# Masked-adjacency kernel: x ahead of the adjacency, one statistics pass, remainder on GpSimd, row groups 15, 15, 10

### What does this kernel compute?

```python
# x, h0: (5000, 128) f32; adj: (5000, 5000) f32, mostly zeros; y: one-hot, (5000, 16)
h = relu(layernorm(x, eps=1e-5))                 # no weights
a = adj * (y @ y.T)                              # keep an entry where both labels agree
a = a / max(sum(abs(a), axis=1), 1e-12)
out = x + 0.9 * (a @ h) + 0.1 * h0
```

### Which lines change?

- All of x is loaded ahead of the adjacency; y and its transpose come by ScalarE's queue. The statistics of all 40 blocks are taken at once, before the first mask, where before ten blocks came first and thirty after the first two chunks.
- The remainder's mask moves from VectorE to GpSimd, in two steps. The two small transfers of its labels move from ScalarE's queue to SyncE's, behind the first five adjacency loads.
- In the last group every fourth chunk's sign test is ScalarE's (five in all); GpSimd and TensorE leave these out.
- Of each sign sum, the closing matmul is gone; the last adjacency block of the last group is masked, summed, scaled and stored in two pieces (6 and 4 row blocks). The one-hot test and the flag's reduction move to the end.
- Row groups are 15, 15 and 10 blocks; part 1 of h is made after chunk 1, not 3.

```diff
-    GROUP = [14, 13, 13]
+    GROUP = [15, 15, 10]
...
-    RELU_AT = (-1, 3, 5, 9)
-    STAGES = [slice(0, PART), slice(PART, B)]
+    RELU_AT = (-1, 1, 5, 9)
+
+    PIECES = [(0, 6), (6, GROUP[-1])]
...
     def sign_on_act(g, c):
-        return c == CHUNKS - 1
+        return c == CHUNKS - 1 or (g == NG - 1 and c % 4 == 3)
...
         def _(sp):
-            def load_x(n):
+            for n in range(B // PART):
                 bs = slice(n * PART, (n + 1) * PART)
                 sp.dma_start(x_sb[:, bs, :], x[:, bs, :]).then_inc(x_loaded[n], 16)
-            sp.dma_start(yt_sb.bitcast(F32), y_t[:, :]).then_inc(yt_loaded, 16)
-            load_x(0)
-            sp.dma_start(y_sb[:, :, :], y[:, :, :]).then_inc(y_loaded, 16)
...
+            def store_piece(first, end):
+                b = FIRST[NG - 1]
+                sp.wait_ge(rows_ready, b + end)
+                sp.dma_start(out[:, b + first:b + end, :], out_sb[:, first:end, :]).then_inc(out_stored, 16)
+
+            def spread_remainder_labels():
+                sp.dma_start(rem_adj[:, :], rem[:, :]).then_inc(rem_loaded, 16)
+                sp.wait_ge(labels_narrow, len(label_tiles))
+                sp.dma_start(rem_labels[:, :], label_u8[0:REM, :].rearrange("r (s k) -> r s k", k=RK),
+                             ).then_inc(rem_labels_placed, 16)
+                sp.wait_ge(label_col_ready, 1)
+                sp.dma_start(rem_label_col[:, :],
+                             label_col[0:REM, NB:B].rearrange("r (s k) -> r s k", s=1).to_broadcast([REM, RC // REM, 1]),
+                             ).then_inc(rem_label_placed, 16)
...
                              ).then_inc(a_loaded[slot], 16)
-                if g == 0 and c == 1:
-                    for n in range(1, B // PART):
-                        load_x(n)
-                    sp.dma_start(rem_adj[:, :], rem[:, :]).then_inc(rem_loaded, 16)
+                if q == SLOTS - 1:
+                    spread_remainder_labels()
...
-            def place_remainder():
+            def mask_remainder():
+                pool.wait_ge(rem_loaded, 16)
+                pool.wait_ge(rem_label_placed, 16)
+                nc.gpsimd.tensor_scalar(rem_same[:, :], rem_labels[:, :], rem_label_col[:, 0:1], None,
+                                        ALU.is_equal).then_inc(rem_compared, 1)
+                pool.wait_ge(rem_compared, 1)
+                nc.gpsimd.tensor_tensor(rem_m[:, :], rem_same[:, :], rem_adj[:, :], ALU.mult).then_inc(rem_masked, 1)
...
         def _(act):
+            act.dma_start(yt_sb.bitcast(F32), y_t[:, :]).then_inc(yt_loaded, 16)
+            act.dma_start(y_sb[:, :, :], y[:, :, :]).then_inc(y_loaded, 16)
...
+            def sum_last_block():
+                for n, (first, end) in enumerate(PIECES):
+                    pe.wait_ge(masked, NG * NB + n)
+                    sum_blocks(NG - 1, NB - 1, first, end).then_inc(sums_closed, 1)
...
-            find_variance(0)
+            find_variance()
             find_label_col()
-            keep_labels(0)
-            find_affine(0)
+            find_affine()
+            for g in range(NG):
+                keep_labels(g)
...
-                    if (g, c) == (0, 1):
-                        find_variance(1)
-                    if (g, c) == (0, 2):
-                        find_affine(1)
-                    if (g, c) == (0, 4):
-                        check_one_hot()
-                    if (g, c) == (0, 5):
-                        mask_remainder()
                     if g > 0 and c == 0:
-                        finish_sums(g - 1)
-            finish_sums(NG - 1)
+                        finish_sums(g - 1, 0, GROUP[g - 1])
+
+            dve.wait_ge(out_stored, 16 * (NG - 1))
+            check_one_hot()
+            dve.wait_ge(base_ready, B // PART)
+            for n, (first, end) in enumerate(PIECES):
+                finish_sums(NG - 1 + n, first, end)
+                finish_rows(NG - 1, NG - 1 + n, first, end)
 
             dve.wait_ge(checked, CHECKS + 2)
             wait_own(nc.vector.tensor_scalar(bad_seen[:, :], bad[:, :], 0.0, None, ALU.not_equal))
             nc.vector.reduce_sum(bad_p[:, :], bad_seen[:, :], AX.X).then_inc(bad_ready, 1)
-            finish_rows(NG - 1)
```

More of the change, by code:

```diff
@@ L88, in build_masked_adjacency @@
         rem_labels = sb("rem_labels", [RC, RK], U8)
+        rem_same = sb("rem_same", [RC, RK], BF16)
         rem_m = sb("rem_m", [RC, RK], BF16)
@@ L137, in build_masked_adjacency @@
         relu_ready, h_ready, base_ready = sem("relu_ready"), sem("h_ready"), sem("base_ready")
-        rem_masked, masked = sem("rem_masked"), sem("masked")
+        rem_compared, rem_masked, masked = sem("rem_compared"), sem("rem_masked"), sem("masked")
         neg_made, neg_used = sem("neg_made"), sem("neg_used")
@@ L177, in _ @@
         def _(sp):
-            def load_x(n):
+            for n in range(B // PART):
                 bs = slice(n * PART, (n + 1) * PART)
                 sp.dma_start(x_sb[:, bs, :], x[:, bs, :]).then_inc(x_loaded[n], 16)
-            sp.dma_start(yt_sb.bitcast(F32), y_t[:, :]).then_inc(yt_loaded, 16)
-            load_x(0)
-            sp.dma_start(y_sb[:, :, :], y[:, :, :]).then_inc(y_loaded, 16)
             def store_group(g):
[L187 to L190, removed]
+                sp.wait_ge(out_ready, g + 1)
                 sp.dma_start(out[:, FIRST[g]:FIRST[g] + GROUP[g], :], out_sb[:, 0:GROUP[g], :]).then_inc(out_stored, 16)
+            def store_piece(first, end):
[11 more added lines that the diff above has]
+                             ).then_inc(rem_label_placed, 16)
             for g, c in every:
@@ L204, in _ @@
                              ).then_inc(a_loaded[slot], 16)
-                if g == 0 and c == 1:
-                    for n in range(1, B // PART):
-                        load_x(n)
-                    sp.dma_start(rem_adj[:, :], rem[:, :]).then_inc(rem_loaded, 16)
+                if q == SLOTS - 1:
+                    spread_remainder_labels()
                 if g > 0 and c == 6:
                     store_group(g - 1)
-            store_group(NG - 1)
-            sp.wait_ge(out_stored, 16 * NG)
+            for first, end in PIECES:
+                store_piece(first, end)
+            sp.wait_ge(out_stored, 16 * (NG - 1 + len(PIECES)))
             def general_path():
@@ L262, in base_part @@
                 nc.gpsimd.tensor_tensor(x_sb[:, bs, :], x_sb[:, bs, :], part, ALU.add).then_inc(base_ready, 1)
-            def place_remainder():
+            def mask_remainder():
[5 more added lines that the diff above has]
+                nc.gpsimd.tensor_tensor(rem_m[:, :], rem_same[:, :], rem_adj[:, :], ALU.mult).then_inc(rem_masked, 1)
+                pool.wait_ge(rem_masked, 1)
                 pool.wait_ge(m_rem_cleared, 1)
-                pool.wait_ge(rem_masked, 1)
                 pool.dma_start(m_rem[0:REM, :].rearrange("r (s k) -> r s k", k=RK), rem_m[:, :]).then_inc(rem_placed, 16)
@@ L293, in _ @@
                 if (g, c) == (0, 6):
-                    place_remainder()
+                    mask_remainder()
                 for n in range(B // PART):
@@ L302, in _ @@
         def _(act):
+            act.dma_start(yt_sb.bitcast(F32), y_t[:, :]).then_inc(yt_loaded, 16)
+            act.dma_start(y_sb[:, :, :], y[:, :, :]).then_inc(y_loaded, 16)
             act.wait_ge(bad_cleared, 1)
             nc.scalar.activation(root[:, 0:1], bad[:, 0:1], ACT.Sqrt).then_inc(table_ready, 1)
[L306 to L311, removed]
             for k, (g, i, w) in enumerate(label_tiles):
-                if k == tiles_through[0]:
-                    find_root(0)
                 act.wait_ge(labels_spread, k + 1)
@@ L318, in _ @@
                                      ).then_inc(labels_narrow, 1)
[L320 to L326, removed]
+            act.wait_ge(table_ready, 1)
+            act.wait_ge(var_ready, 1)
+            nc.scalar.activation(root[:, :], var[:, :], ACT.Sqrt).then_inc(root_ready, 1)
             def relu_part(n):
-                act.wait_ge(affine_ready, 1 + (n > 0))
+                act.wait_ge(affine_ready, 1)
                 if n >= 2:
@@ L372, in _ @@
             for g, c in every:
-                if (g, c) == (0, RELU_AT[1]):
-                    find_root(1)
                 check_low_bits(g, c)
@@ L404, in _, with sum_blocks @@
             pe.wait_ge(ones_ready, 2)
-            def sum_block(g, b):
-                q = place[g, b // 2]
+            def sum_blocks(g, b, first, end):
                 at = g * NB + b
[L409 to L412, removed]
+                for k in range(first, end):
                     if b == 0 and g > 0 and k % PER_BANK == 0 and k < GROUP[g - 1]:
@@ L419, in sum_block @@
                                           skip_group_check=True)
-                mm.then_inc(m_used, 1)
+                return mm
+            def sum_block(g, b):
+                if g == 0 and b % PART == 0:
```

(86 more changed lines are left out.)

### What does the profiler show before the change?

One profiled execution on the slowest core, in us unless ns is written; L12 is line 12 of the kernel. 1 busy time (PEld: TensorE's weight loads), 2 busy tenths in 40 slices (PEclk: granted clock), 3 DMA queues, 4 the chain that ended last, 5 costly groups with the idle time before them and its releaser, 6 DMA issues.

```text
span 291.4 us, 10379 instructions
## 1 busy us (share of the span) xinstructions
PE 243.3 (83%) x4737; PEld 235.9 (81%) x4737; DVE 252.3 (87%) x223; ACT 213.4 (73%) x213; POOL 215.1 (74%) x101
## 2 busy tenths in 40 slices
PE   2307669789989999599999898998699999999970
PEld 0007669789979999499999897998599999999970
DVE  0999999999999797997949988999999499999943
ACT  3587269999975678897747767779898377777840
POOL 7029906999999999798978977666797677777600
PEclk9999979799979999979999997999599999999997
DMA  7999999689999999999999999999999999998202
GB/s 201 422 397 420 415 418 394 229 365 306 418 416 413 419 415 417 417 418 416 418 418 417 416 415 415 416 415 418 417 417 422 417 418 418 415 417 368 107 2 118
DMA packets 18060, 109.30 MB, mean 375 GB/s; under 512 B 1392, under 2 KB 1472, under 8 KB 18000
## 3 DMA queue, kind: packets, MB, share of 16 engines
q1 hardware_dynamic: 17216, 105.90, 89.8%
q10 hardware_dynamic: 752, 2.66, 2.3%
q0 software_dynamic: 48, 0.08, 0.1%
HBM read 105.89 MB, written 2.62 MB: 372 GB/s over the span
## 4 chain that ended last, share of the span: by engine, by line
PE 32%; DMA 25%; DVE 16%; POOL 15%; issue 9%; ACT 1%; SPq 0%; POOLq 0%; ACTq 0%; DVEq 0%
DMA a_ring<-adj_t 23%; PE ps L416 13%; PE ps L418 13%; POOL neg L275 13%; DVE m_ring L553 7%; PE ps L438 6%; DVE stats L514 3%; DMA x_sb<-x 2%; POOL h_full L260 1%; DVE out_sb L579 1%; ACT h_full L334 1%; DVE var L518 1%; DVE var L517 1%; DVE ps L538 1%; DVE mean L516 1%
## 5 line engine op out<-in xcount | busy, mean ns | idle before, releaser
L553 DVE SCALAR_TENSOR_TENSOR m_ring<-ps,label_col,a_ring 128x1792 bf16<-128x1792 uint8 (+2 forms) x117 | 222.0, 1946 | 22.2 <-DMA a_ring<-adj_t 19.9
L416 PE MATMUL ps<-h_sb,m_ring 128*128 128x129 f16 x1560 | 199.0, 226 | 26.8 <-POOL h_sb L254 11.7
L358 ACT ACTIVATE junk<-a_ring 128x3584 uint8<-128x3584 uint16 (+5 forms) x60 | 174.5, 2921 | 47.1 <-DMA a_ring<-adj_t 47.0
L418 PE MATMUL ps<-h_sb,m_ring 128*128 128x128 f16 x1560 | 198.9, 227 | 0.0
L275 POOL TENSOR_SCALAR neg<-a_ring 128x3584 bf16<-128x3584 f32 (+2 forms) x57 | 169.1, 2981 | 35.4 <-DMA a_ring<-adj_t 33.0
L416 PEld LDWEIGHTS ps<-h_sb,m_ring 128*128 128x128 bf16 x1560 | 157.8, 102 | 29.8 <-issue 17.9
L418 PEld LDWEIGHTS ps<-h_sb,m_ring 128*128 128x128 bf16 x1560 | 156.1, 100 | 0.0
L438 PE MATMUL ps<-h_sb,neg 128*128 128x1 f16 x1520 | 46.2, 163 | 5.0 <-POOL neg L275 5.0
L438 PEld LDWEIGHTS ps<-h_sb,neg 128*128 128x128 bf16 x1520 | 43.8, 96 | 5.9 <-POOL neg L275 5.7
L252 POOL CAST h_sb<-h_full 128x1280 f16<-128x1280 f32 x4 | 5.5, 1370 | 23.4 <-ACT h_full L334 23.4
L334 ACT ACTIVATE h_full<-x_sb,shift,rstd 128x128 f32<-128x128 f32 x40 | 15.8, 481 | 4.3 <-DVE shift L532 2.2
(11 more groups left out here) (59 smaller groups left out, 59.4 us busy)
## 6 DMA issues: line engine op xcount, KB each, us to landing
a_ring<-adj_t SPq DMA_DIRECT2D x19, 1792.0 KB, 13.8
a_ring<-adj_t SPq DMA_DIRECT2D x19, 1664.0 KB, 16.6
a_ring<-adj_t SPq DMA_DIRECT2D x19, 1544.0 KB, 15.2
x_sb<-x SPq DMA_DIRECT2D x4, 640.0 KB, 15.5
h_full<-h ACTq DMA_DIRECT2D x4, 640.0 KB, 8.8
result<-out_sb SPq DMA_DIRECT2D x2, 832.0 KB, 7.1
a_ring<-adj_t SPq DMA_DIRECT2D x1, 896.0 KB, 11.7
result<-out_sb SPq DMA_DIRECT2D x1, 896.0 KB, 12.9
```

The costliest lines, as they stand in the source:

```text
L358: nc.scalar.activation(junk[k % 2][:, 0:nb * w].rearrange("p (b i) -> p b i", i=w), a_u16[:, q % SLOTS, 0:nb, 0:2 * w:2], ACT.Copy, accum_ ...
L416: nc.tensor.matmul(acc(k, 0, W1), m, h_sb[:, b, 0:W1], start=(b == 0 and k % PER_BANK == 0), stop=False, skip_group_check=True)
L418: mm = nc.tensor.matmul(acc(k, 0, F), m, h_sb[:, b, W1:W], start=False, stop=(b == NB - 1), skip_group_check=True)
L553: nc.vector.scalar_tensor_tensor(m_ring[:, at % MR, 0:WIDTH[g]], label_row[g], label_col[:, b:b + 1], a_ring[:, q % SLOTS, b % 2, 0:WIDTH[ ...
```

### How fast was the old version?

| what | value |
|---|---|
| time, median of 3 runs | 292.94 us (292.7 to 293.95) |
| the profiled execution's own time | 293.23 us |
| its span | 291.4 us |
| mean granted TensorE clock | 0.952 |
| PE, DVE busy | 243.3 us (83%), 252.3 us (87%) |
| ACT, POOL busy | 213.4 us (73%), 215.1 us (74%) |
| moved by DMA | 109.30 MB, mean 375 GB/s |

### Faster or slower?

About level: a run takes 0.28% more time than it did.

The changed kernel takes 293.88 us (median of 18 runs, 293.22 to 294.61) where the kernel before takes 292.99 us (18 runs): a ratio of 1.0028, with a 95% interval of 1.0017 to 1.0039. It is slower by about a quarter of a per cent. Its profiled execution took 293.82 us, with a span of 292.0 us and a granted TensorE clock of 0.960.

What follows compares the result with a forecast made beforehand. The adjacency stream, about 420 GB/s, was taken to bound the kernel, with gains only at its pauses and behind its last load. 3 us off at the end and 0.5 back in the middle gave 290.3 us, range 285.5 to 293.5.

Steps and rivals of the forecast that it cites:

- 3 us won at the end: Behind the last load: ten-block rows about 1 us cheaper, last store a third as large; about 2 us less, TensorE's lag slightly smaller.
- half a microsecond lost in the middle: Early stream: the new pause for late labels about replaces the old pauses; even, or half a microsecond worse.
- GpSimd's wait of 10.2 us for part 1 of h: After four sign passes, done at 36 us, GpSimd idles for late VectorE statistics; making the part early removes this.
- a wait for the labels: GpSimd's first sign pass waits for labels behind five loads on SyncE's queue; begins near 35 us, not at 23.4.
- the case in which the labels land early: Faster side case: the labels land early, the pauses vanish and the time is 285 us.
- pauses worth 6 us: Two stream pauses in the kernel before, around 52 to 56 and 64 to 72 us; missing bytes worth about 6 us.
- the pause, the step that failed: Ring drained from 35 us, first slot free near 39; a pause of about 6 to 7 us with the issue.
- TensorE's lag: At the end of the kernel: claimed to shrink slightly, with no size of its own.
- the ring held through the first group by a late GpSimd: Slower side case: the pause grows to 10 us, time 294.5 us; chance of any slower result 0.14.
- the ordinary case: Labels land near 35 us, pause 6 to 7 us, 3 us off and 0.5 back: 290.3 us.

### Why the prediction failed: the gain at the end was there, and a larger pause ate it

The prediction was 290.3 us, from 3 us won at the end and half a microsecond lost in the middle. Measured were 293.88 us, 0.3% slower than before instead of 0.9% faster, and above the range's upper bound of 293.5.

**The main cause.** The byte labels of the remainder, which GpSimd's sign passes wait for because the passes overwrite the labels' buffer, were moved from ScalarE's DMA queue to SyncE's, behind x, five adjacency loads and the remainder. With this one transfer put back on ScalarE's queue, and all else of the change kept, the kernel took 285.29 us: 8.2 us less than the change as it stood (its ratio to before fell from 1.0028 to 0.9748, and 0.0280 of 293 us is 8.2 us). That part of the change alone, put into the kernel before, cost 2.5 us.

**Right: what would go and what would come.** The prediction said that GpSimd's wait of 10.2 us for part 1 of h would vanish, and that a wait for the labels would take its place while the ring ran dry. Both are in the trace. It also gave 285 us for the case in which the labels land early, and with the labels early the kernel took 285.3. That number met in part by luck: it was built on pauses worth 6 us that vanish and an end worth 3, while in that kernel the stream gained 2.0 us over the kernel before and the end 5.7.

**Wrong in size: the pause, the step that failed.** The prediction let the labels land near 35 us, when the five chunks ahead of them are through, had the first slot free near 39, and so priced the pause at 6 to 7 us, with the middle even or half a microsecond worse. It took the labels' landing for the moment at which those five chunks are through. The rate fell off at 36 us, as that sum has it within a microsecond, but GpSimd started at 39.2: the remainder and the labels themselves still had to pass, 0.2 MB, at 80 and 8 GB/s in the slices from 36 to 40 us. The first slot came free at 42.6 (39.23 and one pass of 3.37), its load was issued at 42.72, and the full rate was back near 46. The stream lacked 8.2 us there.

The forecast also let the old pauses vanish altogether. By 80 us the stream was 4.0 us behind the kernel before (27.30 MB moved against 28.98, at 420 GB/s), not 0.5: 2.1 by the larger pause (8.2 against about 6), 2.0 in the slices at 54 to 56 and 78 to 80 us, and 0.5 before 36 us, less 0.6 that the kernel before lost in other slices. From 40 to 100 us SyncE's issues of the loads waited for GpSimd's sign passes for 72.7 us in sum, and for the masks for 0.9. The two slow slices come behind GpSimd's split of part 1 (45.91 to 49.8) and its mask of the remainder (70.36 to 74.3), which stand between its passes; that these cause them is argued, and no run moved them away.

**Missing: the turn to the last group.** The prediction had no term for it, and the stream lost 2.5 us there (393 GB/s from 200 to 240 us, where it had 419). ScalarE scales fifteen rows and then runs behind the chunks, as its timeline of the changed kernel shows:

```profile
227.06 3.97 ACT L354 ACTIVATE out_sb<-ps,recip 128x128 f32<-128x128 f32 x15 [0.47 <-DVE recip L584]
230.81 2.25 ACT L363 ACTIVATE junk<-a_ring 128x2320 uint8<-128x2320 uint16 x1
...
246.88 2.14 ACT L363 ACTIVATE junk<-a_ring 128x2320 uint8<-128x2320 uint16 x1 [1.03 <-DMA a_ring<-adj_t]
```

It first waits for a load again at 246.88. With row groups of 14, 13 and 13 blocks the dip was gone (418 GB/s), and with ScalarE's extra sign tests taken away it stayed (395), so it belongs to the widths. Of the 2.5 us only 1.2 last to the end: with the old widths the last pair's mask started 1.2 us earlier. That it is ScalarE that the loads wait for there is read from the trace, in which the chain of waits runs through its scaling and its reads of the chunks from 227.06 to 245.9 us; no run took its scaling away.

**Wrong in size, the other way: the end.** It was put at 3 us, most of it behind the sums, with TensorE's lag "slightly" smaller. Behind the sums 2.4 us were won. The lag, from the last pair's mask to the first read of the sums, shrank by 3.4 us (9.4 to 6.0), which the prediction had not sized. Of the end's 5.7 us in all, 2.5 come with the narrow last group: with groups of 14, 13 and 13 the end took 15.4 us, in place of 12.9 with the change and 18.7 before.

Taken together: 6.3 us lost by the stream, 5.7 won at the end, 0.6 us of span more. The mechanism that carried the time to the other side was named, the ring held through the first group by a late GpSimd, with pauses of 10 us and 294.5 us in all; the pause and the two slow slices lack 10.2 us (8.2 and 2.0), and the time was 293.88. But this was priced as an unlikely case, while the ordinary case had been cut too short. That the time came so near is again luck in part: that case held neither the larger gain at the end nor the slow turn.

### What carries over to other kernels?

A small transfer that an engine waits for belongs in a queue without large loads ahead of it; here a copy of 39 KB behind five loads of 1.97 MB cost 8.2 us. When such a wait is estimated, do not stop counting when the large loads are through; count up to the first slot loaded again: the small transfers at the tail, one pass of the engine, the issue and the landing each stand in the pause. And where two waits can hold a ring, one of them hides part of the other: the same late labels cost only 2.5 us in the kernel before, where GpSimd had a wait of 10.2 us of its own.

### What did the runs show of the hardware?

Some of VectorE's small operations with two inputs in SBUF (the on-chip memory) took 1.4 to 3.1 us while GpSimd ran its sign passes, and about 0.2 us without them. VectorE's timeline of the kernel before, 22 to 43 us, with GpSimd's four passes running from 23.44 to 36.04:

```profile
28.45 1.37 DVE L516 TENSOR_TENSOR mean<-stats 128x30 f32<-128x30 f32 x1
29.86 3.08 DVE L517 TENSOR_TENSOR var<-mean 128x30 f32<-128x30 f32 x1
32.97 3.12 DVE L518 SCALAR_TENSOR_TENSOR var<-var,stats 128x30 f32<-128x30 f32 x1
36.13 0.21 DVE L520 TENSOR_TENSOR var<-var,stats 128x30 f32<-128x30 f32 x1
```

The same operations in the kernel before with the labels on SyncE's queue, where GpSimd was idle from 21.6 to 36.36 (VectorE, 5 to 60 us):

```profile
28.47 0.21 DVE L517 TENSOR_TENSOR mean<-stats 128x30 f32<-128x30 f32 x1
28.72 0.19 DVE L518 TENSOR_TENSOR var<-mean 128x30 f32<-128x30 f32 x1
28.94 0.21 DVE L519 SCALAR_TENSOR_TENSOR var<-var,stats 128x30 f32<-128x30 f32 x1
```

Each ends with a pass of GpSimd (a pass takes 3.15 us), and the three lost 7 us together; all three lie on the chain of waits that leads to part 1 of h in the kernel before. The Trainium skill, in "SBUF — State Buffer", section "Who interferes with whom", says that a VectorE instruction with two SBUF inputs contends with a GpSimd instruction that reads SBUF; the trace agrees, with 3.1 us against 0.2.

Within one DMA queue the small transfer waited for the large ones; from the other queue it was through before 28.4 us, beside the same loads. The copy's issue was at 15.72 us on the one and at 12.37 on the other, so the issue explains at most 3.4 of the 10.8 us between the starts of GpSimd's passes. The Trainium skill, in "DMA: Bandwidth & Descriptors", section "Queues, rings and completion order", has each DMA engine take descriptors in ring order and change between the queues that have work, and the two runs agree with that (39.2 us against 28.4 at the latest). The same page of the Trainium skill, in its section "Issuing engines are not separate DMA queues", says that starting transfers from several engines saves only the time of the issue; here the choice of queue was worth 8.2 us, so for a small transfer that an engine waits for the measurement decides against that sentence.

The issue of a transfer can take long itself: SyncE's issue of the remainder, behind x and five loads, took 9.1 us in the changed kernel (6.58 to 15.67), where it took 0.43 us in the kernel before, behind x, y and two loads. What held it no run shows. With the labels on ScalarE's queue it took as long (9.0 us) and GpSimd began at 28.4 all the same; so it is hardly what delayed the labels, whose copy, issued at 15.72, still had the loads ahead of it until 36 us.
